# A four-layer vision hybrid on one core: unnormalised neighbourhood weights, scan decays in PSUM, strided filter inputs

## The diff under test

L0: the weights go to the transpose as exp leaves them; the inverses are spread to 32 columns for each head, transposed by a TensorE matmul with the identity, copied to SBUF by VectorE and multiplied into the averaged values there. The value bias moves into a column computed once, the last projection comes one window later.

L1: decays are written to three PSUM banks instead of eight SBUF buffers. B rows are stored to DRAM and loaded back to all partitions, four rows in one DMA, instead of a TensorE matmul and a ScalarE copy. The drive, the multiply with C and the state copy take both halves in one instruction; the state copy moves to ScalarE. The four-tap convolution becomes four TensorE matmuls with tap-scaled weights, the rectifier moves to ScalarE, the log's rounding error from GpSimd to VectorE. The ring of h and hc falls from four units to two pairs, the C row from two PSUM banks to one.

L3f: the transform of the filters shares a block with the making of the weight matrices; the inputs are transposed from strided columns, so that the DFT takes them from SBUF without the pass through DRAM.

```diff
@@ neighbourhood
-                pool.tensor_scalar(prob[:, g % PROB_RING, :], prob[:, g % PROB_RING, :], recip[:, t % RING, h:h + 1],
-                                   None, ALU.mult).then_inc(normed, 1)
...
             def turn(t, h):
-                pe.wait_ge(normed, g + 1)
+                pe.wait_ge(p_ready, g + 1)
...
+            def turn_inverse(t):
+                pe.wait_ge(inverted, t + 1)
+                need(pe, spread_copied, t)
+                need(pe, s_read, min(t + 3, NT) * NH0)
+                pe.matmul(s_ps[:, 1, 384:CH], recip[:, t % RING, :, :].rearrange("p h d -> p (h d)"), k["ident"][:, :],
+                          start=True, stop=True, skip_group_check=True).then_inc(spread, 1)
...
+            def mean(t):
+                dve.wait_ge(spread, t + 1)
+                dve.tensor_copy(inv_t[:, :], s_ps[:, 1, 384:CH]).then_inc(spread_copied, 1)
+                dve.wait_ge(spread_copied, t + 1)
+                dve.wait_ge(o_ready, (t + 1) * NH0)
+                dve.tensor_tensor(mean_t[:, t % RING, :], s_ps[:, 0, 384:CH], inv_t[:, :], ALU.mult).then_inc(mean_made, 1)
@@ selective_scan
-A_RING, U_RING, H_RING, HC_RING, B_RING = 8, 4, 4, 4, 4
+A_RING, U_RING, H_RING, HC_RING, B_RING, B_GROUP = 3, 2, 2, 2, 2, 4
...
+            def load(ch, group):
+                spread = bass.AP(tensor=rows_dram, offset=(ch.buf * NST + group * B_GROUP) * CH, ap=[[0, P], [1, B_GROUP * CH]])
+                sp.dma_start(b_row[:, group % B_RING, :, :].rearrange("p n t -> p (n t)"), spread)\
+                  .then_inc(b_loaded[group % B_RING], 16)
...
+            def project_x(n, tap):
+                    mm = pe.matmul(g_ps[:, n, o:CH], w_conv[:, tap, n * P:(n + 1) * P], XN[:, rnd.tokens(shift - o, CH - o)],
+                                   start=(tap == TAP), stop=(tap == 0), skip_group_check=True)
...
+            def decay(ch, s):
+                act.wait_ge(S["scanned"], ch.unit(UNITS, s + 1 + (1 if s < UNITS % A_RING else 0)))
+                act.activation(decay_ps[:, s % A_RING, :], delta[:, ch.buf, half, :], ACT.Exp, scale=a[:, half, n:n + 1])\
+                   .then_inc(S["decayed"], 1)
+
+            def keep(ch, n):
+                act.wait_ge(S["scanned"], ch.unit(UNITS, 2 * n + 2 + A_RING))
+                act.activation(state[:, n, :], h[:, n % H_RING, :, CH - 1], ACT.Copy).then_inc(S["kept"], 1)
...
+                    row = b_row[:, n // B_GROUP % B_RING, n % B_GROUP, :].unsqueeze(1).to_broadcast([P, NHF, CH])
+                    pool.tensor_tensor(drive[:, n % U_RING, :, :], dx[:, ch.buf, :, :], row, ALU.mult).then_inc(S["driven"], 1)
...
+                dve.tensor_tensor_scan(h[:, n % H_RING, half, :], decay_ps[:, s % A_RING, :], drive[:, n % U_RING, half, :],
+                                       state[:, n, half:half + 1], ALU.mult, ALU.add).then_inc(S["scanned"], 1)
...
+                row = c_ps[:, :].unsqueeze(1).to_broadcast([P, NHF, CH])
+                dve.tensor_tensor(hc[:, n % HC_RING, :, :], h[:, n % H_RING, :, :], row, ALU.mult).then_inc(S["weighed"], 1)
@@ short_filter
-                sp.dma_start(u_time.ap()[b, j0:j0 + 4].rearrange("j r d -> r j d"), turned[:, g % UT, :, :]).then_inc(turned_stored[g % UT], 16)
-                        sp.dma_start(u_sub[q * NSUB:(q + 1) * NSUB, :], rows).then_inc(sub_loaded[b], 16)
+            tokens = XN[:, :].rearrange("p (b m g) -> p b g m", b=BATCH, g=T // P)
+                pe.matmul(f_ps[:, n % QB, :], table[:, n % 2, :], u_sub[:, n // 2, :, :].rearrange("p g d -> p (g d)"),
+                          start=True, stop=True).then_inc(transformed, 1)
```

More of the change, by code:

```diff
@@ L1404, in filter_inputs @@
         mus = m.sb("fw_mus", [P, 4, 3, P])
+        phi, table = m.sb("fs_phi", [NSUB, 2 * NK * SUB]), m.sb("fs_table", [NSUB, 2, 3 * NF])
+        laid = m.sb("fs_laid", [3 * NF, NG, LAGS, KG])
+        ps = m.ps("fs_ps", [3 * NF, 8, CH])
+        phi_loaded, transformed, stored = m.sem("fs_phi_loaded"), m.sem("fs_transformed"), m.sem("fs_stored")
+        copied = [m.sem(f"fs_copied{late}") for late in range(2)]
         mats_loaded = [m.sem(f"fw_mats_loaded{n}") for n in range(2)]
@@ L1409, in filter_inputs, with piece, _ @@
         EXPED, BOTH = 4, (25, 27)
+        def piece(n):
+            late, at = n // 4, n % 4 * 2
+            return ps[:, n, :].rearrange("p (g k o) -> p g o k", g=2, k=KG)[:, :, ::-1, :], at, slice(late * SUB, (late + 1) * SUB)
+        @block.tensor
+        def _(pe):
+            pe.wait_ge(phi_loaded, 32)
+            for g in range(4):
+                for late in range(2):
+                    pe.matmul(ps[:, late * 4 + g, :], table[:, late, :], phi[:, g * CH:(g + 1) * CH], start=True, stop=True)\
+                        .then_inc(transformed, 1)
         @block.sync
         def _(sp):
+            sp.dma_start(table[:, :, :], dram["c_lag_dft"]).then_inc(phi_loaded, 16)
+            sp.dma_start(phi[:, :], dram["L3_ffn_phi"]).then_inc(phi_loaded, 16)
             sp.dma_start(lw[:, :], dram["L3_ffn_log_weights"].to_broadcast([P, 4])).then_inc(loaded, 16)
@@ L1426, in _ @@
         def _(act):
+            for n in range(0, 4):
+                src, g, at = piece(n)
+                act.wait_ge(transformed, 2 * n + 1)
+                act.activation(laid[:, g:g + 2, at, :], src, ACT.Copy).then_inc(copied[0], 1)
             act.wait_ge(loaded, 80)
@@ L1444, in then @@
                 dve.wait_ge(step, count[0])
+            for n in range(4, 8):
+                src, g, at = piece(n)
+                dve.wait_ge(transformed, 2 * (n - 4) + 2)
+                dve.tensor_copy(laid[:, g:g + 2, at, :], src).then_inc(copied[1], 1)
             logits, less, ex, soft, hot, wt = (small[:, n, :] for n in (0, 1, 2, 3, 4, 5))
@@ L1513, in _ @@
         @block.sync
         def _(sp):
[L1515 to L1518, removed]
-                sp.dma_start(u_time.ap()[b, j0:j0 + 4].rearrange("j r d -> r j d"), turned[:, g % UT, :, :]).then_inc(turned_stored[g % UT], 16)
[L1520 to L1525, removed]
-                        sp.dma_start(u_sub[q * NSUB:(q + 1) * NSUB, :], rows).then_inc(sub_loaded[b], 16)
+            sp.dma_start(table[:, :, :], dram["c_src_dft"]).then_inc(table_loaded, 16)
@@ L1553, in _ @@
                 mm.then_inc(ready, 1)
[L1554 to L1565, removed]
         @block.scalar
         def _(act):
[L1569 to L1573, removed]
+            for quad in range(QUADS):
+                act.wait_ge(transposed, quad + 1)
+                act.activation(u_sub[:, quad, :, :], t_ps[:, quad % 2, :, :], ACT.Copy).then_inc(copied, 1)
             for n in range(PIECES):
@@ L1910, in _ @@
                         make(kind)
-                for h in range(NH0):
-                    norm(t, h)
         @block.tensor
@@ L2070, in _ @@
             make(0)
-            for t in range(NT + 1):
+            for t in range(NT + 2):
                 if t < NT:
@@ L2138, in _ @@
                 dve.memset(dbl[:, :, :].bitcast(F32), 0.0)
-                dve.wait_ge(loaded, 144)
+                dve.wait_ge(loaded, 176)
                 dve.tensor_copy(pick[:, :, :], wide[:, :, :]).then_inc(step, 1)
+                for tap in range(NCONV):
+                    dve.tensor_tensor(w_conv[:, tap, :], w_in[:, :], taps[:, tap, :], ALU.mult).then_inc(step, 1)
                 dve.wait_ge(exped, 1)
@@ L2198, in spread, with tokens, before, loads @@
                 return self.b * (CPI * NST + lead) + self.i * (2 * NST) + (self.u * NST + j)
[L2200 to L2211 removed]
+            def tokens(self, shift=0, size=CH):
+                return ds(self.b * T + self.i * (2 * CH) + (self.u * CH - shift), size)
+            def before(self):
+                return Place(self.b, self.i, self.u - 1)
+        C_LEAD = 1
+        LOADS = CPI * NST // (B_GROUP * B_RING) + 1
+        b_loaded = (S["b_loaded0"], S["b_loaded1"])
+        def loads(ch, group):
+            per = NST // (B_GROUP * B_RING)
+            return ch.b * (16 * LOADS) + ch.i * (32 * per) + (16 * ch.u * per + 16 * (group // B_RING + 1))
+        TAP = NCONV - 1
         def run(steps, rnd, slot=None):
@@ L2217, in run, with _, store @@
                     step(rnd)
+        @block.sync
+        def _(sp):
+            def store(rnd):
+                sp.wait_ge(S["rows_copied"], rnd.round(2, 2))
+                sp.dma_start(rows_dram.ap()[rnd.buf, :, :], rows[DTR:DTR + NST, :]).then_inc(S["rows_stored"], 16)
+            def load(ch, group):
+                spread = bass.AP(tensor=rows_dram, offset=(ch.buf * NST + group * B_GROUP) * CH, ap=[[0, P], [1, B_GROUP * CH]])
+                sp.dma_start(b_row[:, group % B_RING, :, :].rearrange("p n t -> p (n t)"), spread)\
+                  .then_inc(b_loaded[group % B_RING], 16)
+            sp.sem_inc(S["rows_stored"], 16)
+            for b in range(BATCH):
+                rnd = Place(b, 0, 0)
+                store(rnd)
```

(90 more changed lines are left out.)

446 lines of the change are left out of this document (166 added, 280 removed).

## The computation

```python
# L0, two layers: 7x7 neighbourhood attention, 4 heads of 32 channels
attn = einsum('bijhd,bijpqhd->bijhpq', q, win(k)) + bias
out = einsum('bijhpq,bijpqhd->bijhd', softmax(attn), win(v)) @ w_p.T + b_p
# L1: 256 inner channels, 16 states, 4 taps, one step for each of 4096 tokens
xc = silu(conv_b + sum(xin[t - 3 + k] * conv_w[:, k] for k in range(4)))
dt, B, C = split(xc @ x_proj_w.T)
delta = softplus(dt @ dt_proj_w.T + dt_proj_b)
h = exp(delta * A) * h + delta * B * xc        # one h for each channel and state
y = (sum_n(h * C) + xc * D) * silu(z)
x = x + y @ out_proj_w.T
# L3f: 16 spectral filters phi, causal FFT convolutions, then d x d matrices
U_plus = irfft(rfft(phi) * rfft(u)); U_minus = the same for u * (-1)^t
out = sum_k s_k * (U_plus_k @ Mp_k + U_minus_k @ Mm_k) + sum_i shift(u, i) @ Mu_i
```

## Where the time went without the edit

| what | value |
|---|---|
| time, median of 2 runs | 7794.77 us (7790.28 to 7799.26) |
| profiled execution, time and span | 7789.9 us, 7788.1 us |
| busy over the span: PE, DVE, ACT, POOL | 81%, 69%, 46%, 28% |
| 100 to 900 us, inside L0: PE, DVE, ACT, POOL busy, granted clock | 587.27, 459.18, 473.29, 602.17 us; 0.97 |
| 1200 to 2600 us, inside L1: the same | 967.74, 1196.97, 587.87, 767.15 us; 0.72 |

### Its profile

How to read it: one execution, slowest core, us unless ns; L and a number is a source line. 1 busy time by engine, 2 the same in 40 slices (tenths; PEclk the granted TensorE clock), 3 DMA queues, 4 the chain that set the end, 5 groups by cost and what they waited for, 6 DMA issues and landing times. The chain is left out here.

```text
span 7788.1 us, 101699 instructions
## 1 busy us (share of the span) xinstructions
PE 6335.8 (81%) x31647; PEld 3603.5 (46%) x31647; DVE 5382.7 (69%) x10269; ACT 3543.7 (46%) x5996; POOL 2177.6 (28%) x1870
## 2 busy tenths in 40 slices
PE   5767746676667669999876999999997489999998
PEld 3545512222222226767432333333332148888886
DVE  5555558888888873233366788888885328888887
ACT  3656534434444441222202366666665235555554
POOL 5767715555555540000100000000000113233231
PEclk9999976777777779999888799999998689999999
DMA  1000000000000000000002100000001342222221
GB/s 41 2 8 2 2 9 1 0 0 0 0 0 0 0 1 1 1 1 1 4 0 90 34 23 23 23 22 20 22 13 59 98 106 56 57 50 57 55 57 46
DMA packets 150852, 191.52 MB, mean 25 GB/s; under 512 B 40604, under 2 KB 128260, under 8 KB 147716
## 3 DMA queue, kind: packets, MB, share of 16 engines
q1 hardware_dynamic: 150388, 185.78, 10.0%
HBM read 140.88 MB, written 44.30 MB: 24 GB/s over the span
## 5 line engine op out<-in xcount | busy, mean ns | idle before, releaser
L904 DVE TENSOR_REDUCE l3s_part_max<-l3s_max_ps 128x1 f32<-128x512 f32 (+3 forms) x2304 | 1350.3, 640 | 265.8 <-PE l3s_max_ps L826 192.9
L883 ACT ACTIVATE l3s_weights<-l3s_exp_ps 128x1024 f32<-128x1024 f32 (+3 forms) x1152 | 1036.3, 952 | 672.4 <-PE l3s_exp_ps L805 411.7
L2387 POOL TENSOR_TENSOR ss_drive<-ss_dx,ss_b_row 128x512 f32<-128x512 f32 x512 | 815.5, 1608 | 677.6 <-ACT ss_b_row L2328 378.5
L2449 DVE TENSOR_TENSOR_SCAN ss_h<-ss_decay,ss_state,ss_drive 128x512 f32<-128x512 f32 x512 | 883.6, 1728 | 169.3 <-ACT ss_decay L2341 130.2
L2277 PE MATMUL ss_y_ps<-ss_hc,ident 128*128 128x512 f32 x1024 | 775.1, 859 | 271.5 <-DVE ss_hc L2458 271.4
L1719 ACT ACTIVATE lf_w<-lf_w_ps 128x512 fp32r<-128x512 f32 x1024 | 653.5, 644 | 624.7 <-PE lf_w_ps L1660 601.4
L1752 DVE TENSOR_TENSOR lf_w<-lf_w_ps,lf_w 128x512 fp32r<-128x512 f32 x1024 | 700.0, 685 | 279.7 <-ACT lf_w L1719 279.3
L826 PE MATMUL l3s_max_ps<-l3s_k,l3s_q 48*128 48x512 f32 (+3 forms) x2304 | 746.4, 476 | 91.7 <-DVE l3s_part_max L904 35.9
L1660 PE MATMUL lf_w_ps<-lf_toep,lf_u 128*128 128x512 f32 x3072 | 757.3, 395 | 16.9 <-POOL lf_toep L1642 16.0
L1678 PE MATMUL lf_y_ps<-lf_w,stu_nk 128*128 128x512 f32 x3072 | 741.9, 390 | 0.0
L826 PEld LDWEIGHTS l3s_max_ps<-l3s_k,l3s_q 48*128 48x128 f32 x2304 | 324.3, 191 | 755.7 <-DVE l3s_part_max L904 636.5
(11 more groups left out here) (340 smaller groups left out, 10120.9 us busy)
## 6 DMA issues: line engine op xcount, KB each, us to landing
stu_toep_raw<-stu_spectra SPq DMA_DIRECT2D x256, 260.0 KB, 5.0
l_qk<-l3p_part SPq DMA_DIRECT2D x8, 2048.0 KB, 10.5
l3s_q<-l_qk SPq DMA_DIRECT2D x64, 128.0 KB
l3s_k<-l_qk SPq DMA_DIRECT2D x64, 128.0 KB
l_ctx<-l3s_out SPq DMA_DIRECT2D x256, 32.0 KB
stu_u_freq<-sf_u_hat SPq DMA_DIRECT2D x64, 128.0 KB, 2.4
lf_u_raw<-stu_u_freq SPq DMA_DIRECT2D x64, 128.0 KB, 5.5
X<-x SPq DMA_DIRECT2D x2, 2048.0 KB, 10.4
```

The lines of the kernel that those rows point to most:

```text
L883: act.activation(weights[:, e % PW_RING, :, q0:CH], exp_ps[:, e % E_RING, :, q0:CH], ACT.Exp, scale=scale)\
L904: dve.tensor_reduce(part_max[:, u, t, ck:ck + 1], max_ps[:, g % M_RING, 0:width], AX, ALU.max).then_inc(reduced, 1)
L2387: pool.tensor_tensor(drive[:, s % U_RING, :], dx[:, ch.buf, half, :], b_row[:, n % B_RING, :], ALU.mult)\
L2449: dve.tensor_tensor_scan(h[:, s % H_RING, :], decay[:, s % A_RING, :], drive[:, s % U_RING, :], state[:, s:s + 1], ALU.mult, ALU.add).then ...
```

## Timing with the edit

The kernel now needs 4.7% less time.

The changed kernel takes 7429.3 us (7427.64 to 7430.96), the kernel before 7794.77 us: a ratio of 0.9531, 95% interval 0.949 to 0.9572. The profiled execution has a span of 7429.2 us against 7788.1 us, 358.9 us less.

What follows compares the result with a forecast made beforehand. It took GpSimd, then TensorE, to bound L0 and VectorE to bound L1. Savings of 130 us in L0, 320 us in L1 and 30 us in L3f sum to 480 us, giving 7315 us, range 7080 to 7580 us.

Steps and rivals of the forecast that it cites:

- L0, 130 us forecast: L0: GpSimd's normalisation sets the pace, TensorE is next; 1.0 of 1.7 us back in each of 128 windows, 130 us.
- L1's work: L1, VectorE: scans 1.73 to 1.3 us, 14 us less a chunk; convolution gone, 6 us; 320 us over 16 chunks.
- L1's idle time: L1, before scans: with three decays ahead, 10 us a chunk (138 us) should not fall, may grow by some microseconds.
- L3f, 30 us forecast: L3f: one 12 us wait on the store through DRAM goes and the filter transform is hidden, 30 us.
- The other side: L1 scans stay 1.73 us, ScalarE stops VectorE each step (112 us a chunk), L0 gains nothing: 7880 us; no own chance.

## Review

### Why the prediction was right in direction and too large

It forecast 7315 us, from 130 us in L0, 320 us in L1 and 30 us in L3f; measured were 7429.3 us, from 159, 156 and 54 us. The kernel became 4.7% faster because GpSimd's normalisation left L0 and VectorE lost 352 us of work in L1, of which 248 us come from the scan with its decays in PSUM (512 scans took 883.6 us and now take 636.0 us); L3f gave the smallest part.

**L0, 130 us forecast, 159 us measured.** It said that GpSimd sets the pace and that TensorE would be the next limit. The first held: the kernel before with these multiplications left out, and nothing else, ended L0 at 754.6 us for 992.0 us, and TensorE was then busy for 630.79 of the 675 us from 75 to 750 us. But VectorE and TensorE did not have room for the inverses: with them left out of the changed kernel L0 ended at 754.0 us for 832.8 us, so they cost 79 us. On TensorE the matmul that turns them took 49.6 us, and its wait for VectorE's mean rose from 2.3 to 43.1 us. The largest piece of VectorE's work on them is the reciprocal, 944 ns for 128 columns in each of 128 windows (120.9 us), where two of 166 ns stood before; no run took it out alone. The forecast was near because it took only 1.0 us of a window where 1.9 us were free (237 us over 128 windows); 1.2 us came.

**L1's work, right.** It said that a scan would fall from 1.73 to 1.3 us with one operand in PSUM. It fell to 1.27 us, and with the three decay buffers put back in SBUF alone the mean was 1.58 us and L1 72 us longer. It expected 20 us less of VectorE's time in a chunk; busy time fell by 22 us (352 us over 16 chunks).

**L1's idle time, the step that failed.** It said that with only three decays ahead the 10 us of waiting in a chunk "should not fall and may grow by some microseconds", and counted none of it. VectorE's idle time in L1 grew from 239 to 436 us, 12 us a chunk, so 352 us less work made the stage only 156 us shorter. The three buffers that it named are not the cause either: with the decays in SBUF six buffers waited as long as three (202.6 and 203.0 us). What holds the scan is ScalarE standing in its fixed order at a result of TensorE that is queued behind the sums of the state, one or two units (scans) after the matmul: 195 of the 269 us of waiting for decays come right behind such a step. The change itself had brought the two together: in the kernel before, ScalarE read the projection for the gate silu(z) nine units after TensorE's step for it and waited there for 0.3 us over L1, and the rows two units after and waited 3.5 us; now it is one unit for each, and 82.7 and 126.1 us. With ScalarE's steps reading SBUF and no matmul, the wait before the scans, for decays and drives, fell from 290 to 54 us and the kernel to 7149.74 us; with the steps placed three or four units behind the matmuls, the whole computation and the three PSUM banks kept, it fell to 96 us and the kernel took 7204.27 us. Both runs also moved ScalarE's copy of the finished chunk, behind which 36 us of the waiting stood. The shorter scans seem to have made it worse, as the same number of scans covers less time: with scans of 1.58 us the wait was 203 us, with 1.27 us 290 us. Of the growth some 85 us are another wait, that of the multiply with C for the scan just ahead of it (0.39 us each); it was still 83 us in the kernel with later steps. With the state copy put back on VectorE between the two (and six decay buffers in SBUF) some 49 us stood before the multiply, but the 256 copies took 0.17 us each; no run took it away whole.

**L3f, 30 us forecast, 54 us measured.** Right in kind, too small. The stage's own marks divide it. From the first matmul of the filter transform to the norm of the inputs it took 65.9 us for 88.8, so the hidden transform gave 23 us. The transposes, which no longer wait for the store, took 12.2 us for 26.5, 14 us less. The other 16 us, which the prediction left out, came in the transform of the inputs and the short convolution behind them (74.3 us for 90.5): the transform takes 64 matmul instructions of 592 ns over all 128 rows where 128 stood, and now comes ahead of the convolution. No run took this last part apart.

**The other side.** The strongest way to a slower kernel was scans of 1.73 us and a stop at each step, 7880 us. VectorE did stand still longer, 12 us a chunk, but the scans did get shorter and L0 did gain, so it did not happen.

### What to carry to other kernels

When an engine that works in program order has side steps between its main work, look at the distance between the producer's instruction and the consumer's read. Here it set most of the stall, and the depth of the main ring did not: place the read far enough behind that the producer's queue has passed. A faster main loop can make such a step dearer, since the same lead covers fewer microseconds, so read the idle time of the limiting engine again after each speed-up. When work moves off the pacing engine, price what is added on the next one: here the inverses, among them a reciprocal over 128 columns where four would hold all the sums, took back 79 of the 237 us that L0 had to give.

### What the hardware showed

With its decays in SBUF a scan does not merely run slower beside GpSimd; it waits for it. In the changed kernel with the three decay buffers put back in SBUF, a drive ran from 1712.79 us for 2.36 us; the two scans from 1714.06 us took 3.34 us, and two that met no work of GpSimd, at 1710.26 us, took 2.45 us. Each of the 178 scans there that began while GpSimd was at work ended 1.08 us after GpSimd's instruction, whether 0.77 or 2.2 us of that had been left. The scan's range is 1252 to 3308 ns, in PSUM 1252 to 1284 ns. The Trainium skill, page "SBUF — State Buffer", section "SBUF: two separate sides", says that VectorE and GpSimd share a pair of SBUF ports as an exclusive lock, taken for a whole instruction by whichever starts first, for a VectorE operation with two SBUF inputs against a GpSimd one that reads SBUF, among others; the trace agrees, with scans of 1.27 us once one input left SBUF and up to 3.31 us with both in it.

The wait goes both ways. No drive of that run began during a scan, and the drives did not get longer (median 2359 ns, in the changed kernel 2358). But GpSimd's product with xc (the next chunk's step widths times its inputs), which did begin during a scan, took 0.9 us longer; the two kernels in the same order, in the tile view:

```profile
L2379 POOL TENSOR_TENSOR ss_dx<-ss_delta,ss_xc x18: 2343/3268/3277, 1019.4 to 2594.5; 128x1024 f32<-128x1024 f32 x18
```

```profile
L2379 POOL TENSOR_TENSOR ss_dx<-ss_delta,ss_xc x18: 2341/2352/2362, 1020.0 to 2526.4; 128x1024 f32<-128x1024 f32 x18
```

TensorE's granted clock also moved. It was 0.77 in L1 of the changed kernel; in the kernel with ScalarE's steps placed three or four units behind the matmuls, which has the same matmuls and fewer gaps, it was 0.87 over the scans (length, busy times, clock, DMA):

```profile
1028.00:2318.40 1290.40, 898.34 (x1834) 354.90 (x1835) 1065.56 (x910) 658.09 (x1088) 640.41 (x271) 0.87 0.14 54
```

0.87 lies nearer to the level of 2.4 GHz, and TensorE's busy time was 898.34 us for 1041.73 us. So stalls and clock may feed each other: gaps, a lower clock, slower sums ahead of a projection, and longer waits for it. In the changed kernel four matmul instructions of the sums ahead of a row projection took 3.62 us in a stretch (1715 to 1720 us) with a granted clock of 0.52; in the kernel with later steps the four ahead of the same projection took 1.88 us at 1.00 (1736.5 to 1738.4 us). Yet the first chunk of the first input in the changed kernel took 84.2 us at 0.73 and that of the second 84.0 us at 0.78, with 12.7 and 12.1 us of waiting for decays. How much the clock adds to the stalls is argued and not shown, since no run changed the clock alone.
